# Placing column sums, output matmuls and output weights at the turn between two batches

## What was changed

Three of the column sums of batch 1 are left for step TURN + 1, ahead of its group sums, and the list of the others is dealt out anew. In step TURN + 2 the second output matmul of the chunk stands right behind the first, ahead of the excitation, and the output weights of batch 1 are made ahead of the comparison.

```diff
@@ -70,8 +70,9 @@
 UNITS = [2, 2, 3, 2, 3, 2, 3, 2, 3, 2, 3, 3]
 TURN = len(UNITS) - 1
 FIRST_FOLDS = 1
-FOLDS = [1, 2, 3, 2, 3, 3, 3, 3, 3, 3, 3, 2]
-assert FIRST_UNITS + sum(UNITS) == FIRST_FOLDS + sum(FOLDS) == PIECES * CH
+FOLDS = [1, 2, 2, 3, 2, 3, 2, 3, 2, 3, 2, 3]
+LAST_FOLDS = PIECES * CH - FIRST_FOLDS - sum(FOLDS)
+assert FIRST_UNITS + sum(UNITS) == PIECES * CH and LAST_FOLDS == 3
 
 
 
@@ -548,6 +549,8 @@
                 if g == TURN + 2:
                     weigh(1)
                 scale(g, 1)
+                if g == TURN + 2:
+                    out_weights(1)
                 if g + 2 < B * CH:
                     compare(g + 2)
                 if g < len(UNITS):
@@ -556,8 +559,6 @@
                     total(1)
                 if g == TURN + 1:
                     relu(1)
-                if g == TURN + 2:
-                    out_weights(1)
 
         @block.tensor
         def _(pe):
@@ -661,16 +662,21 @@
                     pe.wait_ge(wout_done, 2 * WOUT)
                 gain(g, 0)
                 if g == TURN + 2:
+                    gain(g, 1)
                     excite(1)
                 if g + 2 < B * CH:
                     spread_s(g + 2)
+                if g == TURN + 2:
+                    spread_rstd(1)
+                    continue
                 if g == TURN + 1:
+                    for _ in range(LAST_FOLDS):
+                        fold(1, folds)
+                        folds += 1
                     group_sums(1)
                 gain(g, 1)
                 if g == TURN + 1:
                     squeeze(1)
-                if g == TURN + 2:
-                    spread_rstd(1)
                 if g < len(FOLDS):
                     for _ in range(FOLDS[g]):
                         fold(1, folds)
```

## What the kernel has to compute

```python
v = (x - m) / jnp.sqrt(var + eps)              # group norm, 32 groups of 2 channels
def se(z, w1, b1, w2, b2):                     # squeeze and excitation
    h = relu(einsum('bcl,oc->bol', z, w1) + b1)
    return sigmoid(einsum('bol,co->bcl', h, w2) + b2)
zt = se(mean(v, axis=2), ...)                  # means over T: the column sums
zf = se(mean(v, axis=3), ...)                  # means over F: from the row statistics
s = einsum('bctf,oc->botf', zf[:, :, :, None] * zt[:, :, None, :], wf) + bf
d = where(s > THRESHOLDS[None, :, None, None], s, 0.0)       # 23 thresholds
g = einsum('bktf,ck->bctf', d, wf2) + bf2[None, :, None, None]
return x + g * v                               # x: (16, 64, 256, 256) float32
```

## Baseline

| what | before |
| --- | --- |
| median of 3 runs | 228.3 us (227.37 to 229.47) |
| profiled execution, its own time | 229.88 us |
| its span on the slowest core | 228.1 us (all cores 223.5 to 228.1) |
| mean granted TensorE clock, by core | 0.947 to 0.965 |
| PE, DVE, ACT, POOL busy | 75%, 82%, 46%, 36% of the span |
| chain that ended last | DVE 32%, DMA 24%, PE 16%, issue 12%, ACT 11% |

### One profiled run, no edit

One profiled execution on the slowest core, in us unless ns is written; L12 is line 12 of the kernel. 1 busy time (PEld: TensorE's weight loads), 2 busy tenths in 40 slices (PEclk: granted clock), 3 DMA queues, 4 the chain that ended last, 5 costly groups with the idle time before them and its releaser, 6 DMA issues.

```text
span 228.1 us, 2857 instructions; the slowest of 8 cores (223.5 to 228.1 us)
## 1 busy us (share of the span) xinstructions
PE 171.8 (75%) x1060; PEld 89.9 (39%) x1060; DVE 187.8 (82%) x250; ACT 105.5 (46%) x78; POOL 82.7 (36%) x99
## 2 busy tenths in 40 slices
PE   0666556652978989698989899389799999999720
PEld 0333223331535445355555454125444443544200
DVE  0487778877487999999999999974999999999940
ACT  2000000000014755554545463533799999999770
POOL 0000000000012844443535352350587778777700
PEclk9999999998599999999999999956999999999995
DMA  6999999999999949998999999404457777887788
GB/s 211 292 306 335 338 333 351 341 333 328 348 330 333 363 196 289 368 323 302 336 352 274 352 254 381 198 19 167 185 247 302 323 329 303 342 335 309 299 365 164
DMA packets 10237, 67.61 MB, mean 296 GB/s; under 512 B 1264, under 2 KB 1264, under 8 KB 2544
## 3 DMA queue, kind: packets, MB, share of 16 engines
q1 hardware_dynamic: 9936, 67.11, 83.6%
q10 hardware_dynamic: 288, 0.32, 0.6%
HBM read 33.88 MB, written 33.55 MB: 296 GB/s over the span
## 4 chain that ended last, share of the span: by engine, by line
DVE 32%; DMA 24%; PE 16%; issue 12%; ACT 11%; POOL 2%; SPq 0%; ACTq 0%; DVEq 0%
DMA ring<-x 24%; DVE bn L423 14%; DVE ring L518 7%; PE ps_s L621 6%; DVE ring L513 5%; ACT dcomp L370 5%; PE ps_w L634 5%; DVE maskb L497 4%; ACT ring L383 4%; PE ps_w L569 2%; POOL dcomp L322 1%; PE ps_h L607 1%; PE ps_f L584 1%; POOL small L316 1%; ACT dcomp L375 1%
## 5 line engine op out<-in xcount | busy, mean ns | idle before, releaser
L423 DVE BATCH_NORM_STATS2 bn<-ring 128x6 f32<-128x512 f32 x128 | 80.2, 691 | 18.7 <-DMA ring<-x 18.7
L322 POOL TENSOR_TENSOR dcomp<-dcomp,maskb 128x512 f32<-128x512 f32 x62 | 70.6, 1160 | 60.3 <-DVE maskb L497 60.3
L634 PE MATMUL ps_w<-dcomp,wout 64*128 64x512 f32 x256 | 71.5, 629 | 10.0 <-DVE ring L513 5.5
L383 ACT ACTIVATE ring<-ring,small 128x2048 f32<-128x2048 f32 x30 | 60.1, 2004 | 37.3 <-DVE ring L513 24.7
L518 DVE SCALAR_TENSOR_TENSOR ring<-ring,small,ps_w 128x1024 f32<-128x1024 f32 x43 | 54.5, 1276 | 6.3 <-PE ps_w L634 6.1
L569 PE MATMUL ps_w<-ring,par 128*64 128x256 f32 x256 | 35.5, 425 | 27.4 <-DMA ring<-x 20.5
L370 ACT ACTIVATE dcomp<-ps_s,par 128x1024 f32<-128x1024 f32 x31 | 37.0, 1195 | 7.7 <-PE ps_s L621 7.7
L621 PE MATMUL ps_s<-gates,wide 64*128 64x256 f32 x256 | 36.0, 397 | 2.9 <-ACT gates L363 0.7
L634 PEld LDWEIGHTS ps_w<-dcomp,wout 64*128 64x128 f32 x256 | 24.2, 190 | 31.4 <-POOL dcomp L322 18.2
L569 PEld LDWEIGHTS ps_w<-ring,par 128*64 128x64 f32 x256 | 18.6, 150 | 43.0 <-DMA ring<-x 27.2
L621 PEld LDWEIGHTS ps_s<-gates,wide 64*128 64x128 f32 x256 | 25.7, 190 | 23.0 <-issue 19.7
(11 more groups left out here) (44 smaller groups left out, 29.7 us busy)
## 6 DMA issues: line engine op xcount, KB each, us to landing
ring<-x SPq DMA_DIRECT2D x30, 1024.0 KB, 12.7
out<-ring SPq DMA_DIRECT2D x30, 1024.0 KB, 4.3
ring<-x SPq DMA_DIRECT2D x4, 512.0 KB, 13.0
out<-ring SPq DMA_DIRECT2D x3, 512.0 KB, 5.7
out<-ring SPq DMA_DIRECT2D x2, 256.0 KB, 6.4
par<-packed ACTq DMA_DIRECT2D x1, 283.5 KB, 10.5
par<-packed ACTq DMA_DIRECT2D x1, 32.0 KB, 6.1
```

Of the source, the lines that this page charges most:

```text
L322: nc.gpsimd.tensor_tensor(d, d, maskb[:, g % MASKS, n], ALU.mult).then_inc(compared, 1)
L383: nc.scalar.activation(chunk(g), chunk(g), ACT.Identity, bias=bias).then_inc(out_ready, 1)
L423: last = nc.vector.bn_stats(bn[:, row:row + 2].rearrange("p r m -> p (r m)"), ring[:, g % RING, n, k].rearrange("p (r f) -> p f r", r=EVEN))
L634: last = nc.tensor.matmul(ps_w[:, n, k], wout[rows, b], dcomp[rows, g % COPIES, n], start=True, stop=True)
```

## On the chip

The kernel needs nearly the same time, 0.46% less.

The changed kernel takes 227.27 us (median of 20 runs, 225.0 to 229.75) against 228.25 us before (20 runs, 226.63 to 229.47). The ratio is 0.9954, with a 95% interval of 0.9934 to 0.9974: about 1.05 us faster, a difference that is small and clear of noise. Forecast were 226.6 us, range 224.3 to 228.8.

A forecast was written before the change was run, and what follows sets the result against it. No engine full; a chain of waits through TensorE and VectorE bounds the kernel. Warm 3 to 4 us, cold 0 to 1.5, about equally likely, slowest core less lucky: 1.7 us gained, 226.6 us, range 224.3 to 228.8.

The forecast's parts named there:

- The sums fit into the wait and cost nothing: At the turn, three lagging column sums (2.81 us) fit TensorE's 3.91 us wait, ending about 1 us before the group sums.
- A held clock takes about 1 us off each group of matmuls: Behind the turn, eight spreading matmuls take 2.08 us cold, 1.13 us later; each such group about 1 us shorter.
- Held or fallen about equally likely, the slowest core the unlucky one: Clock behind the turn: held, or fallen three microseconds later, about equally likely; the slowest of eight cores tends to be less lucky.
- The second scaling 4.3 us earlier on a warm core: Behind the turn, warm: second output matmul ahead of excitation and spreading, scaling starts at about 154.3 us instead of 158.62.
- The output weights ahead of the comparison take back about 1.4 us: Weights (1.09 us and a short step) ahead of the comparison: GpSimd's compression comes only about 2.9 us earlier.
- the warm case: TensorE's clock holds behind the turn: the changed sums and order together gain 3 to 4 us.
- The cold case: The clock falls three microseconds later; spreading is cold, the weights wait for the matmul behind it, 0 to 1.5 us left.
- at worst 1.3 us slower than before: Clock falls, excitation 2 us later, comparison and compression wait for the weights: costs about 1.3 us, ends at 229.6 us.

## Afterwards

### Why the prediction held in its time, and which steps missed

**The main cause.** The kernel became about 1.05 us faster (ratio 0.9954, 0.9934 to 0.9974) because the stretch from the group sums of batch 1 to the last scaling became shorter, for two reasons. The new order shortens it, warm and cold: from 69.16 to 68.36 us where the clock was held on all cores, and from 73.1 to between 71.0 and 71.2 us on cores whose clock fell about 2 us behind the start of the group sums. The three column sums in TensorE's wait keep its clock at 2.4 GHz on part of the cores: before, the granted clock fell to 0.50 on all eight cores of both profiles, after the change on three of eight. A core that the sums kept warm took 68.4 us with the new order, against 69.3 to 73.2 us before. How the 1.05 us divide is not shown. With the order changed alone the ratio was 0.9967 (0.9935 to 0.9999) and the slowest core's mean span 225.5 us; with the sums moved alone it was 0.9981 (0.9943 to 1.002), not to be told from no change, and 226.3 us, against 226.4 us before and 225.3 us after the whole change. The timed runs thus give the order at least as large a part as the sums: the slowest core counts, and that is mostly one on which the clock falls, where only the order helps.

The gain stays small because on some core the clock still fell in the holes that are left. With matmuls whose results nothing reads in these holes, all eight cores took 68.36 us and the kernel 225.49 us, ratio 0.9879 (0.9846 to 0.9912). That shows that the clock is what the change had left behind. The Trainium skill says in "TensorE: Matmul & The Clock Gate", section "What's actually happening", that the throttled state is the default and that activity releases it; these traces agree, with 1.00 on eight cores once work that nobody needs fills the wait, and 0.50 on some without it.

**The sums fit into the wait and cost nothing: right.** The column sums take 2.81 us, and TensorE still waits 1.17 us for the last statistics, where it had waited 3.91 us.

**A held clock takes about 1 us off each group of matmuls: right.** Eight spreading matmuls took 1.14 us warm against 2.08 us cold, the eight records of the two output matmuls 1.99 against 3.79 us.

**Held or fallen about equally likely, the slowest core the unlucky one: right.** Five of eight cores held it in the one profile. In the timed runs the slowest cores had a mean clock of 0.955 where all cores had 0.963. It is a matter of chance, as far as the traces show: two cores of one execution whose group sums began 145.57 and 145.59 us behind their own starts, with the same work ahead of them, differed, one kept 1.00 and the other fell to 0.50 at about 147.5 us. The Trainium skill, in the same section of "TensorE: Matmul & The Clock Gate", calls the watching of TensorE's activity free-running, that is not started by the kernel; this pair of cores fits that.

**The second scaling 4.3 us earlier on a warm core, since VectorE waits 3.30 us for the second output matmul: right in the sum, wrong in the share.** The second scaling of step 13 began 7.5 us behind the group sums on a warm core of the changed kernel, against 11.9 us on the core that was read, 4.4 us earlier. But most of that is the clock: on a warm core with the old order it begins after 8.4 us, and the wait for the matmul is 0.80 us and not 3.30. The matmul's place by itself brought nothing: with the clock held on all cores and the output weights late, the old place gave 69.16 us from group sums to last scaling, the new place 69.24 us. What it does is to move VectorE's wait from ahead of the scaling (0.80 us) to ahead of the comparison (0.88 us), where the output weights fill it. On a cold core the excitation then starts 8.5 us behind the group sums instead of 6.8 us, with the clock falling at the same moment, and the turn is still 2 us shorter; the clock is back 3 us earlier there, and what brings it back the runs do not show.

**The output weights ahead of the comparison take back about 1.4 us: missed, with the wrong sign.** The forecast had the compression 2.9 us earlier and not 4.3, for the weights ahead of it; it came 3.5 us earlier. Moved back behind the comparison on cores with the clock held, the weights made the time from group sums to last scaling 0.88 us longer (69.24 against 68.36 us). The prediction charged the weights at 1.09 us, the duration they had while GpSimd was busy. Ahead of the comparison GpSimd is idle, that instruction takes 0.29 us, and with the matmul in its new place both instructions of the weights lie in a wait for ScalarE's copy.

**3 to 4 us in the warm case, 1.7 us as the forecast: the size was off.** The term that was mis-sized is the start. The core that was read had a turn of 72.7 us, from an execution whose eight cores had a mean span of 226.2 us; the mean of 24 timed runs is 224.2 us. Against the core that was read a warm core gained 4.3 us, but against the mean turn of the two profiles of before, 71.1 us, it gained 2.8. The timed gain was 1.05 us. That the time came so near the forecast is in part luck: the start was taken too long, and the weights were charged where they helped.

**The cold case: 0 to 1.5 us left, or at worst 1.3 us slower than before.** The first is about right and the second did not come. On cores whose clock fell at the same moment, the new order made the turn 0.4 to 2 us shorter, and in the profiles no core took longer than 71.2 us with it, where before 73.2 us were reached.

### What to carry to other kernels

A wait of TensorE ahead of a short serial chain can cost more behind it than in it, when the chain is then run at half clock; independent work can fill such a wait, and even useless matmuls can pay (0.7 to 0.8% here). Holding the clock on most cores brings little while one core still loses it. Such a gain is judged on all cores and in several executions: each core draws its own lot, the slowest counts, and one profile of before overstated what there was to win. An instruction that is moved is priced with the neighbours that it will have, not with the ones that it had, and a move that brings nothing by itself can open the hole that another one needs.

### What the runs showed of the hardware

What a fall of the clock costs the same code depends on its moment: 0.2 to 4 us here, against the 69.15 us of the old order with the clock held. In two profiles of the kernel before, all sixteen cores fell, and from group sums to last scaling they took from 69.3 to 73.2 us; the shortest had the clock back 4 us behind the start of the group sums, the longest more than 14 us behind it. Six of these sixteen cores, all with 72.7 us or more, had the clock down for over 10 us; of the eleven cores that fell with the new order, none had it down for as much as 7 us.

A `tensor_scalar` of VectorE over 128x128 float32 took 0.29 us with GpSimd idle and 1.09 us when GpSimd's multiplication had begun 0.15 us earlier: it ended at 159.81 us, and the first of the two multiplications, 1.16 us each in this trace, at about 159.73 us. The Trainium skill states in "SBUF — State Buffer", section "Who interferes with whom", that VectorE and GpSimd share a pair of ports, that `tensor_scalar` is among VectorE's operations that can take it, and that the later one blocks until the other's instruction is done. The trace fits that: the instruction ended 0.08 us behind the first multiplication. A slower rate in place of a wait is not ruled out by a run of its own.
